# Row maxima per half of the queries, and how many of them precede the first exponentials

### What is the reference?

```python
sx = jnp.einsum('bsh,ndh->bnsd', x, hl_w) + hl_b[None, :, None, :]
q = jnp.einsum('bnsd,neod->bneso', sx, wq)
k = jnp.einsum('bnsd,nod->bnso', sx, wk)
v = jnp.einsum('bnsd,nod->bnso', sx, wv)
causal = jnp.where(jnp.tril(jnp.ones((s, s), bool)), 0.0, -jnp.inf).astype(x.dtype)
scores = jnp.einsum('bnesd,bntd->bnest', q, k) * d ** 0.5 + causal
att = jax.nn.softmax(scores, axis=-1)
qkv = jnp.einsum('bnest,bntd->bnesd', att, v)
```

### What does the change do?

The list of maxima is reordered by half of the queries (8 for the first half of both heads, 16 for the second). The head holds the first pair's first 8; the other 16 stand in steps 0 to 4 of that pair. For each later pair one max stands in each step, from step 4 of the pair before to step 3 of its own. DVE writes the negated maxima per half for both heads together, and the folds wait accordingly: the fold of the second half, in step 6, waits for maxima of which the last stands in step 3 (for the first pair, step 4).

```diff
--- before.py
+++ after.py
@@ -51,7 +51,8 @@
 STEPS_0 = 2 * HT
 ALL = PAIRS * STEPS
 
-MAXES = [(i, c) for i in range(T) for c in range(i // HT + 1)]
+MAXES = [(g, i, 0) for g in range(2) for i in range(HT)] + [(g, i, c) for g in range(2) for i in range(HT, T) for c in range(2)]
+EARLY = 2 * HT
 
 
 
@@ -59,10 +60,10 @@
 
 PROJECTIONS = [("x3T", 0), ("x3T", 1), ("sxT", 0), ("sxT", 1), ("k", 0), ("k", 1), ("q", 0, 0), ("q", 0, 1),
                ("v", 0), ("v", 1), ("sxN", 0), ("sxN", 1)]
-HEAD = len(PROJECTIONS) + STEPS
+HEAD = len(PROJECTIONS) + EARLY
 DRAIN = LAG + 12
 SLOTS_ALL = HEAD + ALL + DRAIN
-MAX_STEPS = 20
+CATCH_UP, MAX_AT = 5, 4
 Q_AT = 8
 OT_AT = (STEPS_0 + LAG + 4, STEPS + LAG + 2)
 
@@ -83,16 +84,20 @@
         return [PROJECTIONS[slot]]
     k = slot - HEAD
     if k < 0:
-        return [("max", 0, k + STEPS)]
+        return [("max", 0, k + EARLY)]
     p, s = divmod(k, STEPS)
     jobs = []
     if p < PAIRS and s == 0:
         jobs += [("fold", p, g, 0) for g in range(2)]
     if p < PAIRS and s == STEPS_0 - 2:
         jobs += [("fold", p, g, 1) for g in range(2)]
-    if p + 1 < PAIRS:
-
-        jobs += [("max", p + 1, m) for m in range(*(min(STEPS, -(-STEPS * n // MAX_STEPS)) for n in (s, s + 1)))]
+    if p == 0 and s < CATCH_UP:
+
+        jobs += [("max", 0, m) for m in range(*(EARLY + -(-(STEPS - EARLY) * n // CATCH_UP) for n in (s, s + 1)))]
+    for q in (p, p + 1):
+        m = k - (q - 1) * STEPS - MAX_AT
+        if 1 <= q < PAIRS and 0 <= m < STEPS:
+            jobs.append(("max", q, m))
     for c in range(2):
         q, r = divmod(k - OT_AT[c], STEPS)
         if r == 0 and 0 <= q < PAIRS:
@@ -950,8 +955,8 @@
                         elif kind == "max":
 
                             _, p, m = name
-                            e, n = p // 2, 2 * (p % 2) + m // len(MAXES)
-                            i, c = MAXES[m % len(MAXES)]
+                            g, i, c = MAXES[m]
+                            e, n = p // 2, 2 * (p % 2) + g
                             if m == 0 and p % 2 == 0:
                                 if p == 0:
                                     pe.wait_ge(stacked[0], 16 * 12)
@@ -967,7 +972,7 @@
                         elif kind == "fold":
 
                             _, p, g, c = name
-                            pe.wait_ge(mz_ready, 2 * p + g + 1)
+                            pe.wait_ge(mz_ready, 2 * p + c + 1)
                             dst = open_maps(name)
                             for k, t in enumerate(half_tiles(c)):
                                 last = nc.tensor.matmul(dst[96:P, cols(k)], mz[:, g, t, :], identb[:, :], start=True, stop=True)
@@ -1388,20 +1393,21 @@
                             nc.vector.tensor_copy(sxf[:, bank(name[1])], src[:, :]).then_inc(m_vec, 1)
                         elif kind == "max":
                             _, p, m = name
-                            g = m // len(MAXES)
-                            i, c = MAXES[m % len(MAXES)]
+                            g, i, c = MAXES[m]
                             w = (i % HT + 1) * P if c == i // HT else HALF_N
                             nc.vector.tensor_reduce(mrow[:, g, i, c:c + 1], src[:, 0:w], AX.X, ALU.max).then_inc(m_vec, 1)
-                            if m % len(MAXES) == len(MAXES) - 1:
+                            if m in (EARLY - 1, STEPS - 1):
 
                                 maps_taken(dve, name)
-                                did_m(nc.vector.tensor_tensor(mrow[:, g, HT:T, 0], mrow[:, g, HT:T, 0], mrow[:, g, HT:T, 1], ALU.max))
+                                mine = slice(HT * c, HT * (c + 1))
+                                if c:
+                                    did_m(nc.vector.tensor_tensor(mrow[:, :, mine, 0], mrow[:, :, mine, 0], mrow[:, :, mine, 1], ALU.max))
+                                    turn_m()
+                                if p >= 1:
+                                    dve.wait_ge(m_ready, MAPS_NO[("fold", p - 1, 1, c)] + 1)
+                                did_m(nc.vector.tensor_scalar(mz[:, :, mine, 0], mrow[:, :, mine, 0], -1.0, None, ALU.mult))
                                 turn_m()
-                                if p >= 1:
-                                    dve.wait_ge(m_ready, MAPS_NO[("fold", p - 1, g, 1)] + 1)
-                                did_m(nc.vector.tensor_scalar(mz[:, g, :, 0], mrow[:, g, :, 0], -1.0, None, ALU.mult))
-                                turn_m()
-                                nc.vector.scalar_tensor_tensor(mz[:, g, :, 1], mrow[:, g, :, 0], -1.0, mz[:, g, :, 0],
+                                nc.vector.scalar_tensor_tensor(mz[:, :, mine, 1], mrow[:, :, mine, 0], -1.0, mz[:, :, mine, 0],
                                                                ALU.mult, ALU.subtract).then_inc(mz_ready, 1)
                         elif kind == "gate":
                             g2 = gl[:, :, :, :].rearrange("p t n e -> p t (n e)")
```

### Where does the old version spend its time?

One profiled execution on the slowest core, in us unless ns is written; L12 is line 12 of the kernel. 1 busy time (PEld: TensorE's weight loads), 2 busy tenths in 40 slices (PEclk: granted clock), 3 DMA queues, 4 the chain that ended last, 5 costly groups with the idle time before them and its releaser, 6 DMA issues. The chain is left out here.

```text
span 4205.7 us, 49047 instructions
## 1 busy us (share of the span) xinstructions
PE 3165.1 (75%) x15968; PEld 1925.0 (46%) x15968; DVE 2482.0 (59%) x6293; ACT 1471.1 (35%) x2843; POOL 998.1 (24%) x861
## 2 busy tenths in 40 slices
PE   0016488987898788878887888878887899897537
PEld 0013354555455545544454555544555455554325
DVE  5445654766477557755675657664764264553686
ACT  0001313551355234532454235413551355254111
POOL 0525321123211232113222312131221000101454
PEclk9997759996999789987998799969996999798555
DMA  3435342313231323223321414141412020210120
GB/s 106 60 51 74 57 84 38 96 21 85 42 72 40 81 48 69 46 66 59 63 53 35 89 45 72 16 92 34 99 20 56 16 66 11 61 31 4 47 60 20
DMA packets 176514, 229.63 MB, mean 55 GB/s; under 512 B 41060, under 2 KB 132750, under 8 KB 176206
## 3 DMA queue, kind: packets, MB, share of 16 engines
q1 hardware_dynamic: 153038, 178.48, 15.4%
q0 software_dynamic: 23168, 47.49, 10.7%
HBM read 137.75 MB, written 25.17 MB: 39 GB/s over the span
## 5 line engine op out<-in xcount | busy, mean ns | idle before, releaser
L1394 DVE TENSOR_REDUCE mrow<-ring_m 128x1 f32<-128x512 f32 (+3 forms) x1536 | 809.3, 551 | 841.1 <-PE ring_m L965 545.5
L1113 ACT ACTIVATE probs<-pc 128x512 f32<-128x512 f32 (+3 forms) x1536 | 737.4, 493 | 1237.5 <-PE acc L1021 632.6
L802 POOL DMA_INDIRECT feats<-table,idx x724 | 713.1, 985 | 1899.2 <-DVE agg L1339 1242.1
L1005 PE MATMUL pc<-qs,ks 128*128 128x512 f32 (+3 forms) x1536 | 694.1, 460 | 101.0 <-ACT qs L1090 79.7
L962 PE MATMUL ring_m<-ks,qs 96*128 96x512 f32 (+3 forms) x1536 | 633.1, 440 | 71.7 <-DVE mrow L1394 55.6
L1021 PE MATMUL acc<-probs,values 128*64 128x512 f32 (+3 forms) x3072 | 616.5, 525 | 0.0
L1005 PEld LDWEIGHTS pc<-qs,ks 128*128 128x128 f32 x1536 | 301.8, 197 | 326.3 <-ACT probs L1113 154.6
L962 PEld LDWEIGHTS ring_m<-ks,qs 96*128 96x128 f32 x1536 | 333.2, 219 | 127.7 <-DVE mrow L1394 95.5
L831 POOL TENSOR_TENSOR outs<-outs,pad 128x1024 f32<-128x1024 f32 x32 | 68.2, 2131 | 1003.9 <-DVE outs L1425 1003.8
L854 PE MATMUL ring_f<-ident,xn 128*128 128x128 f32 x192 | 39.9, 358 | 347.3 <-DMA xn<-table 300.5
L1021 PEld LDWEIGHTS acc<-probs,values 128*64 128x64 f32 x3072 | 195.4, 142 | 230.6 <-issue 190.2
(11 more groups left out here) (242 smaller groups left out, 4774.7 us busy)
## 6 DMA issues: line engine op xcount, KB each, us to landing
adj<-in_adj SPq DMA_DIRECT2D x128, 512.0 KB, 4.6
qs<-parts_h SPq DMA_DIRECT2D x192, 128.0 KB
qs<-probs SPq DMA_DIRECT2D x96, 128.0 KB
qs<-parts_l SPq DMA_DIRECT2D x96, 128.0 KB
feats<-table,idx POOLq DMA_INDIRECT x724, 4.3
x_d<-x SPq DMA_DIRECT2D x16, 512.0 KB, 4.7
ks<-parts_h SPq DMA_DIRECT2D x64, 128.0 KB, 2.4
scratch<-in_x SPq DMA_DIRECT2D x8, 512.0 KB, 5.9
```

Source lines behind the costliest of these rows:

```text
L802: nc.gpsimd.indirect_dma_start(feats[h][:, slot - h * HALF[0], :], None, table[:, :], bass.IndirectOffsetOnAxis(ap=idx[:, t, slot:slot + 1 ...
L1005: last = nc.tensor.matmul(pc[k % 2][:, 0:w], ks[:, n, cols(j)], qs[p // 2 % 2][:, n, s0:s0 + w], start=True, stop=not own)
L1113: nc.scalar.activation(probs[k % PROBS][:, 0:w], pc[k % 2][:, 0:w], ACT.Exp, scale=SCALE).then_inc(pr_ready, 1)
L1394: nc.vector.tensor_reduce(mrow[:, g, i, c:c + 1], src[:, 0:w], AX.X, ALU.max).then_inc(m_vec, 1)
```

### How long did it take before?

| | before |
|---|---|
| median of 3 runs | 4237.54 us (4226.62 to 4238.07) |
| profiled execution, its own time | 4207.35 us |
| its span | 4205.7 us |
| PE / DVE / ACT / POOL busy | 75% / 59% / 35% / 24% of the span |
| mean granted TensorE clock | 0.854 of full speed |
| max matmuls, L962 | 1536, mean 440 ns |
| row maxima, L1394 | 1536, mean 551 ns |

### What did the forecast say?

The prediction took PE and DVE waiting for each other to bound the head, and PE the steps behind. From 4237.5 us it took 90 for the shorter head and added 22 for folds: about 4170 us, between 4105 and 4235.

### Faster or slower?

Run time went up by 1.7%.

The changed kernel took 4304.94 us (median of 3 runs, 4288.78 to 4314.31) against 4237.54 us: 1.0172 times the time before, 95% interval 1.012 to 1.0225. It is slower. The profiled execution spans 4303.3 us at a mean granted clock of 0.832, where it was 4205.7 us at 0.854. The profiled execution of the kernel before is quicker than its median (4207.35 against 4237.54 us), so the two profiles differ by 98 us where the medians differ by 67.

The account below looks back on a forecast made before the run.

Parts of the forecast that it names:

- Shortening the head saves 24.4 us per body: Head of the attention stage, 36.6 us: 16 of 24 max slots leave, 24.4 us per body, 195 us over 8.
- The moved work comes back at a clock of 0.93 and costs 13 us, so that 11 us per body are left: Steps behind the head: 19.5 us of half-clock PE work returns as 13 us, leaving about 11 per body, 90 us.
- The later pairs' folds lose 22 us to VectorE: Second-half folds, last maximum three steps ahead instead of five: 0.4 us on each of 56 later pairs, 22 us.
- The 31.4 us in 29 cases: Folds in the kernel before: their waits for DVE, called small now, 31.4 us in 29 cases.
- The strongest way to a slower time: Later pairs: DVE lags, folds stall 2.0 us in each of 56, 112 us against 90: 4260 us; slower 0.1.
- The chances: Whole kernel: 0.8 for faster by over 0.3%, 0.1 for within 0.3%, 0.1 for slower by over 0.3%.

### Why was the prediction wrong?

The prediction said 4170 us, faster; the kernel took 4304.94 us, slower. The main cause of the slower time is that the units of the first layers (pieces of work for another batch, laid over the same slots as the attention) moved up to 16 steps later when 16 head slots went, the experts' hidden-layer matmuls by 11 to 13; there TensorE waits several times in a short stretch, its granted clock falls to half, and the attention runs slowly for 17 us at a time. With the units put back and the maxima left as changed, the kernel took 0.9986 times the time before; with the units moved and the maxima left as before, 1.0239. So the placing of the maxima, which is what the change is about, costs nothing on balance, and gains nothing either: with it alone the stretch up to the first exponential got 6.4 us shorter in the body read (a body is one round of the loop), and the first pair of heads, which took in the 16 maxima, 10.2 us longer.

- **Shortening the head saves 24.4 us per body.** Nearly right in its place: the stretch from the first max matmul to the first score matmul fell from 36.6 to 13.4 us, by 23.2, although the first fold (it puts the row maxima into the query operand) now waits 4.84 us for VectorE. From the last exponential of one body to the first of the next, only 17.6 us were won in the body read: ahead of the head the same 168 matmuls took 67.7 us at a clock of 0.63 where they had taken 62.1 at 0.68.
- **The moved work comes back at a clock of 0.93 and costs 13 us, so that 11 us per body are left.** This is the step that failed: the first three pairs of heads (0 to 2) took 27.6 us more in the body read, against the 17.6 won ahead of them. As an amount of work the step was near: the time of the stretch up to the first exponential and of pairs 0 to 2, each multiplied by its granted clock, fell from 207.0 to 197.9 us, 9 us less. That product is only an estimate; with the units put back it was 214.2 us in a kernel as quick as the one before. But the prediction took the clock of the first pair as given for work that arrives there. The clocks of pairs 0, 1 and 2 fell from 0.96, 1.00 and 0.88 to 0.83, 0.86 and 0.77, and the four stretches took 263.3 us in place of 253.3. The prediction saw that the units would go into the steps behind; it did not ask what each of them then stands beside.
- **What the clock costs was tested by itself.** In the changed kernel, 20 matmuls that do no useful work, put where TensorE waits for ScalarE at the boundaries into pairs 1 and 2, brought the time from 1.0172 to 1.0052 times that of the kernel before. The 17 us behind one of them, into pair 2, ran at a clock of 1.00 in place of 0.50. The waits of 0.46, 0.66 and 0.97 us around it were still there; so it is the clock, and not the waits, that costs most. That accounts for some two thirds of the loss. Nothing was filled in pair 0, which stayed at 0.83, or in the last pair, 7, which takes 40.2 us in the changed kernel where it took 33.9, and 31.2 with the units put back.
- **The later pairs' folds lose 22 us to VectorE.** About right, and small: the idle time of TensorE right ahead of them rose from 4.8 to 23.6 us over the whole kernel, by 18.8, of which 14.1 stand in pair 4 and not 0.4 us in each pair. What they waited for, by the profile, was not the negated maxima, as forecast, but mostly a buffer of the ring that VectorE had still to read. The 31.4 us in 29 cases from which the prediction started count TensorE's waits and those of its weight loads together. The strongest way to a slower time that the prediction named, 2.0 us at every fold, did not happen. The slower time came by a way that it did not name.
- **The chances.** With 0.8 for faster, the prediction treated the order of the other layers' units as neutral. The clock of the kernel before, which moved between 0.88 and 1.00 from pair to pair, gave a reason to doubt that; it was not priced.

What stays open: no unit was moved by itself, so it is argued from the timeline, not shown, that the experts' hidden-layer matmuls are what matters among the units. With the units half of the way back these matmuls cross no boundary, and pairs 1 and 2 took 56.1 and 45.2 us, which fits; but the whole kernel was still at 1.0116, with 43.6 us in pair 7 where the kernel before took 33.9. There the units stand at most one step later, and TensorE's transposes for the first layers wait 6.2 us for ScalarE, where they waited 1.9 in the kernel before; so other units have bad places too, and a shift of one step can matter. Why the clock falls in pair 0 was not tested.

### What carries over to other kernels?

Where several streams of work are laid over one list of slots, taking slots away from one of them moves all the others; cost the new neighbours, or hold the other streams in place and change one thing. Do not price work that moves from a half-clock stretch into a full-clock one at the clock that its new place has now: here that clock fell from 0.96 and 1.00 to 0.83 and 0.86. Read the granted clock around the places where TensorE already waits. When a change shortens the work and lengthens the time, multiply the time of each stretch by its clock before and after, as a rough estimate; if that product fell, look for the waits ahead of each fall of the clock.

### What did the runs show of the hardware?

The clock fell to half after a cluster of short waits, none of them long: 0.46, 0.66 and 1.03 us, and a fourth of 0.97 us in which the fall came, with TensorE busy for 7.80 of the 10.60 us ahead of it. It then stayed at 0.50 for 17.1 us although TensorE was busy for 16.01 of them. Closing the wait of 1.03 us with idle matmuls was enough to avoid this fall, at the boundary into pair 2 in all seven bodies that have it. At the boundary into pair 1, where the filling left 0.63 of 1.89 us in the body read, the falls got shorter in five bodies and stayed 17.1 us long in two.

The Trainium skill, "TensorE: Matmul & The Clock Gate", in its section "A second HAM failure mode: psum-queue depth-cycling", describes a kernel whose TensorE idles for moments between groups of matmuls and whose clock swings between its two levels for it. The traces here agree, with the numbers above. They add that the same wait can be harmless or costly by what stands beside it: the fold's wait of 1.03 us, alone behind the long matmuls of the second layer, stands in the kernel before without a fall.
